# Waits per group in a spectral convolution, and a reordered linear attention, in a two-layer model on one core

## The diff under test

In the convolution, `back` waits for the products of each group in front of that group, where it waited for all eight first; from the second pass on, the wait for a free bank also stands in the first groups of the last, static pass. In attention, the roots of the next sequence's query norm and their scaling move one core step up, and the exponential with them, and `root_mean` moves ahead of `gate`; the key roots follow a step behind. The gate's projection stands in front of the output product of the sequence before. GpSimd no longer makes the decayed keys at five levels: it scales keys within blocks of four, and ScalarE copies the left halves of blocks of 4, 8, 16, 32 and 64 out and multiplies them by the decay of that many tokens in place, so that the array is decayed within a whole tile at the end. These ten operations are interleaved with the eight that normalise the next sequence's tokens, and stand ahead of the copies of v.

```diff
 # gpsimd, operands(b)
-TT(tiles(dk[:, :]), tiles(kk[:, :]), rpw[:, 1:P + 1]..., ALU.mult).then_inc(S["kend"], 1)
+TT(blocks(dk[:, :]), blocks(kk[:, :]), rpw[:, P + 1 - NEAR:P + 1]..., ALU.mult).then_inc(S["knear"], 1)
 TT(near[0], q[:, :], kk[:, :], ALU.mult).then_inc(S["qk"], 1)
...
-for l, h in enumerate(LEVELS):
-    ins = TT(kc[:, l, :].rearrange("p (n c) -> p n c", c=h), left(kk[:, :], h), rpw[:, P - h:P]..., ALU.mult)
-ins.then_inc(S["kc"], 1)
 # scalar
+def decayed(b, last):
+    per = 2 * NL - 1
+    for i in range(2 * NL):
+        l = NL - 1 - i // 2
+        h = LEVELS[l]
+        kept = kc[:, l, :].rearrange("p (n c) -> p n c", c=h)
+        if i:
+            act.wait_ge(S["actK"], per * b + i)
+        if i % 2 == 0:
+            ins = nc.scalar.copy(kept, left(dk[:, :], h))
+        else:
+            ins = nc.scalar.activation(left(dk[:, :], h), kept, ACT.Copy, scale=pw[:, h:h + 1])
+        ins.then_inc(S["actK" if i < per else "kend"], 1)
+        if not last and i < TILES:
+            new_token(b + 1, i)
 def operands(b, first, last):
+    act.wait_ge(S["knear"], b + 1)
...
+    decayed(b, last)
     act.wait_ge(S["v"], b + 1)
...
-    if not last:
-        new_tokens(b + 1, False)
 # scalar, core(b)
-            if k_ in (5, 6):
-                exponential(b + 1, k_ - 5)
+            if k_ in (4, 6):
+                exponential(b + 1, k_ // 2 - 2)
 # tensor, operands(b): vT, then g
-    elif not first:
-        gather_out(b - 1)
     for j in range(2):
         ins = mm(PS[:, b0 + j, :], k[Wn][:, :], xm[x_][...], start=True, stop=True)
     ins.then_inc(S[name], 1)
+if not first:
+    gather_out(b - 1)
 # tensor, core(b)
-    pe.wait_ge(S["kc"], b + 1)
+    pe.wait_ge(S["kend"], b + 1)
...
+        if k_ == 4 and not last:
+            roots(b + 1, 0, False)
         if k_:
             values(k_ - 1)
...
-        if k_ in (4, 5) and not last:
-            roots(b + 1, k_ - 4, False)
+        if k_ == 5 and not last:
+            roots(b + 1, 1, False)
 # vector, operands(b): the queries' decay by one token more
-    pw[:, 0:h]...
+    pw[:, 1:h + 1]...
 # vector, core(b)
         if k_ == 3:
+            if not last:
+                root_mean(stm, b + 1)
             gate(b)
-        if k_ == 4 and not last:
-            root_mean(stm, b + 1)
-        if k_ in (5, 6) and not last:
-            scaled(b + 1, k_ - 5)
+        if k_ in (4, 5) and not last:
+            scaled(b + 1, k_ - 4)
 # convolution, tensor
 def back(i):
-    pe.wait_ge(s_prod, NF * i + NF)
     for j, (cs_, kind) in enumerate(results):
+        if kind == 0:
+            pe.wait_ge(s_prod, NF * i + max(cs_) + 1)
         if j >= 4:
             pe.wait_ge(s_zc, 8 * i + j - 3)
-        elif not isinstance(i, int):
+        elif not isinstance(i, int) or i:
             pe.wait_ge(s_zc, 8 * (i - 1) + j + 5)
```

More of the change, by code:

```diff
@@ L509, in attention @@
         S = {n: m.sem(n) for n in (
-            "in lam ready shift xn res turned hs diff mix proj projc xvc ss ssv root rms rb qn exp "
-            "v vT g vc01 vc23 vc4 kt u Zs rzb nearp nearc vsb vTsb gsb vcsb ktsb qk kend kc qc qin near1 near23 um state rz rg "
+            "in lam knear actK ready shift xn res turned hs diff mix proj projc xvc ss ssv root rms rb qn exp "
+            "v vT g vc01 vc23 vc4 kt u Zs rzb nearp nearc vsb vTsb gsb vcsb ktsb qk kend qc qin near1 near23 um state rz rg "
             "scoreA scoreB maskA maskB maskC av att wo x2 dveM dveO dveC dveF").split()}
@@ L540, in operands @@
                     pool.wait_ge(S["exp"], 2 * b + 2)
-                    TT(tiles(dk[:, :]), tiles(kk[:, :]), rpw[:, 1:P + 1].unsqueeze(1).broadcast_to([P, TILES, P]),
-                       ALU.mult).then_inc(S["kend"], 1)
+                    TT(blocks(dk[:, :]), blocks(kk[:, :]), rpw[:, P + 1 - NEAR:P + 1].unsqueeze(1).broadcast_to([P, SEQ // NEAR, NEAR]),
+                       ALU.mult).then_inc(S["knear"], 1)
                     TT(near[0], q[:, :], kk[:, :], ALU.mult).then_inc(S["qk"], 1)
@@ L545, in operands @@
                         pool.wait_ge(S["scoreB"], KS * b)
-                    for l, h in enumerate(LEVELS):
-                        ins = TT(kc[:, l, :].rearrange("p (n c) -> p n c", c=h), left(kk[:, :], h),
-                                 rpw[:, P - h:P].unsqueeze(1).broadcast_to([P, SEQ // (2 * h), h]), ALU.mult)
-                    ins.then_inc(S["kc"], 1)
                     TT(tiles(qin[:, :]), tiles(q[:, :]), pw[:, 1:P + 1].unsqueeze(1).broadcast_to([P, TILES, P]), ALU.mult).then_inc(S["qin"], 1)
@@ L563, in _, with new_token @@
             def _(act):
[L564 to L570, removed]
+                def new_token(b, t):
+                    n = b * TILES + t
+                    ins = nc.scalar.activation(xn[:, t, :], H[:, n, :], ACT.Identity, bias=shift2[:, bass.ds(n, 1)], scale=rstd2[:, bass.ds(n, 1)])
+                    if t == TILES - 1:
+                        ins.then_inc(S["xn"], 1)
                 def residual(b):
@@ L603, in exponential @@
                     nc.scalar.activation(a[:, :], a[:, :], ACT.Exp, scale=k["rms"]).then_inc(S["exp"], 1)
-                def operands(b, first, last):
+                def decayed(b, last):
[13 more added lines that the diff above has]
+                            new_token(b + 1, i)
+                def operands(b, first, last):
+                    act.wait_ge(S["knear"], b + 1)
+                    if not first:
+                        act.wait_ge(S["scoreB"], KS * b)
+                    if not last:
+                        act.wait_ge(S["turned"], 2 * b + 2)
+                    decayed(b, last)
                     act.wait_ge(S["v"], b + 1)
@@ L656, in _ @@
                 act.wait_ge(S["shift"], 1)
-                new_tokens(0, True)
+                for t in range(TILES):
+                    new_token(0, t)
                 keep_turned(0)
@@ L934, in operands @@
                         ins = TT(qc[:, l, :].rearrange("p (n c) -> p n c", c=h), right(q[:, :], h),
-                                 pw[:, 0:h].unsqueeze(1).broadcast_to([P, SEQ // (2 * h), h]), ALU.mult)
+                                 pw[:, 1:h + 1].unsqueeze(1).broadcast_to([P, SEQ // (2 * h), h]), ALU.mult)
                     ins.then_inc(S["qc"], 1)
```

## The computation

```python
# attention, per sequence; 4 heads of 32 channels, lam: decay per key channel
q = exp(rmsnorm(xq @ Wq.T));  k = exp(rmsnorm(xk @ Wk.T))
v = xv_ @ Wv.T;               g = sigmoid(xg @ Wg.T)
def step(carry, inp):
    A, z = carry; qt, kt, vt = inp
    A = lam[None, :, :, None] * A + kt[..., None] * vt[..., None, :]
    z = lam[None] * z + kt
    return ((A, z), (einsum('bhi,bhij->bhj', qt, A), einsum('bhi,bhi->bh', qt, z)))
_, (S, Zs) = scan(step, (A0, z0), (qT, kT, vT))
x = x + (g * (S / Zs[..., None])) @ Wo.T
...
# convolution, per channel
U = rfft(u, n=2 * L, axis=1);  Kf = rfft(K, n=2 * L, axis=1)
Y = irfft(U * Kf.T[None, :, :], n=2 * L, axis=1)[:, :L, :]
return Y + u * D[None, None, :]
```

## The kernel as it stood

| | |
|---|---|
| median of 3 runs | 1650.28 us (1643.44 to 1654.49) |
| profiled execution, its own time | 1652.09 us |
| its span | 1650.3 us |
| TensorE matmul busy | 1311.1 us (79%) |
| VectorE busy | 1055.8 us (64%) |
| ScalarE busy | 612.8 us (37%) |
| GpSimd busy | 448.3 us (27%) |
| attention, one sequence | 57.6 to 60.2 us |
| convolution, in the span | 1224 to about 1470 us |

### One profiled run, no edit

How to read it: one execution, slowest core, us unless ns; L and a number is a source line. 1 busy time by engine, 2 the same in 40 slices (tenths; PEclk the granted TensorE clock), 3 DMA queues, 4 the chain that set the end, 5 groups by cost and what they waited for, 6 DMA issues and landing times. The chain is left out here.

```text
span 1650.3 us, 26246 instructions
## 1 busy us (share of the span) xinstructions
PE 1311.1 (79%) x9481; PEld 1029.9 (62%) x9481; DVE 1055.8 (64%) x2338; ACT 612.8 (37%) x1155; POOL 448.3 (27%) x300
## 2 busy tenths in 40 slices
PE   4637899889889869997499869975839898858886
PEld 3525777767667656772499858854738787744443
DVE  3838678778867843445899966674265767853443
ACT  2554555545445224433599613221110010013432
POOL 0005414525432400000000057888602422400111
PEclk9967898999989869998555559887969999978998
DMA  3000000000000001113100023336360000000101
GB/s 133 0 15 0 2 1 0 0 0 0 0 0 0 0 14 27 35 42 106 10 0 0 0 54 62 51 64 175 29 182 0 1 1 0 0 0 14 32 25 32
DMA packets 59993, 45.84 MB, mean 28 GB/s; under 512 B 13511, under 2 KB 54426, under 8 KB 58906
## 3 DMA queue, kind: packets, MB, share of 16 engines
q1 hardware_dynamic: 48644, 36.33, 7.2%
q0 software_dynamic: 11264, 8.66, 3.9%
q10 hardware_dynamic: 22, 0.01, 0.0%
HBM read 27.94 MB, written 17.04 MB: 27 GB/s over the span
## 5 line engine op out<-in xcount | busy, mean ns | idle before, releaser
L1539 POOL DMA_INDIRECT ex_sel<-rows,moe_lists x64 | 75.9, 1186 | 419.3 <-DVE moe_lists L1574 400.1
L1327 PE MATMUL banks<-moe_W,all_LM 128*128 (+1 forms) x512 | 117.2, 424 | 13.2 <-DVE all_LM L1424 13.2
L2367 PE MATMUL banks<-sc_YF,sc_inv 128*128 128x256 f32 x448 | 104.6, 398 | 23.8 <-POOL sc_YF L2405 23.8
L1327 PEld LDWEIGHTS banks<-moe_W,all_LM 128*128 128x128 f32 x512 | 112.3, 331 | 14.6 <-issue 10.8
L1466 POOL DMA_INDIRECT acc<-moe_y,moe_lists x64 | 108.5, 1695 | 31.6 <-issue 18.6
L2367 PEld LDWEIGHTS banks<-sc_YF,sc_inv 128*128 128x128 f32 x448 | 89.7, 201 | 38.7 <-issue 17.9
L984 DVE TENSOR_TENSOR at_pm<-banks,at_see 128x768 f32<-128x768 f32 x64 | 58.3, 952 | 76.4 <-PE banks L802 76.4
L2395 ACT COPY all_HX<-banks 128x512 f32<-128x512 f32 x32 | 18.8, 586 | 221.2 <-PE banks L2367 150.4
L802 PE MATMUL banks<-at_qc,at_kc 32*128 32x128 f32 x1280 | 80.9, 317 | 9.6 <-ACT at_pm L635 5.0
L802 PEld LDWEIGHTS banks<-at_qc,at_kc 32*128 32x128 f32 x1280 | 65.7, 207 | 31.2 <-DVE at_pm L984 9.0
L635 ACT COPY at_pm<-banks 32x128 f32<-32x128 f32 (+1 forms) x192 | 56.5, 295 | 75.8 <-PE banks L802 74.0
(11 more groups left out here) (512 smaller groups left out, 3233.3 us busy)
## 6 DMA issues: line engine op xcount, KB each, us to landing
tok_tok<-in_x SPq DMA_DIRECT2D x4, 1024.0 KB, 8.0
acc<-all_HX SPq DMA_DIRECT2D x16, 256.0 KB, 2.3
rows<-rl_xn SPq DMA_DIRECT2D x16, 256.0 KB, 2.4
ex_W<-in_L_ffn_W SPq DMA_DIRECT2D x16, 256.0 KB
out<-ff_yo SPq DMA_DIRECT2D x16, 256.0 KB, 2.2
all_LM<-in_c_fwd SPq DMA_DIRECT2D x1, 2816.0 KB, 10.3
sc_inv<-in_c_inv SPq DMA_DIRECT2D x1, 2816.0 KB, 10.0
ex_sel<-rows,moe_lists POOLq DMA_INDIRECT x64
```

The source lines that it names most:

```text
L1327: ins = nc.tensor.matmul(ps[u][:, q, :], R[u][:, P * q:P * q + P], W2[:, i * 4 + u, :, :].rearrange("p a b -> p (a b)"), start=True, stop= ...
L1539: nc.gpsimd.indirect_dma_start(sel[e % 2][:, c, :], None, rows, bass.IndirectOffsetOnAxis(ap=lists[:, e, c:c + 1], axis=0)).then_inc(s_gat ...
L2367: ins = nc.tensor.matmul(pz[j % 4][:, W_ * h:W_ * h + W_], inv[:, at[c, h] + mat, :], YF[:, c, src, :], start=(n == 0), stop=(n == 2 * len ...
```

## On the chip

The edit saved 3.2% of the run time.

The changed kernel took 1597.29 us (median of 4 runs, 1595.21 to 1598.01) against 1651.22 us (median of 4): a ratio of 0.968, 95% interval 0.966 to 0.969, or 54 us less. The forecast was 1606 us, with a range of 1588 to 1628.

The account below looks back on a forecast made before the run. TensorE was taken to bound each convolution pass, and its waits in convolution and attention were priced: 1650.3 - 20 (convolution) - 24 (attention: roots 18, gate and keys 6) = 1606 us, range 1588 to 1628.

Parts of the forecast that it names:

- The convolution's mechanism: Convolution's inverse parts: TensorE starts on the first products, the last comes in time; 0.7 to 2 us stay in three passes.
- the size: Convolution: 23.8 us of waiting for GpSimd's products in four inverse parts, less what stays in three passes; gain 20 us.
- The roots' step: Attention: the second roots' 2.2 us wait goes; scores, copies and key exponential come about 2.6 us earlier in seven sequences: 18 us.
- the account of the gate and the keys: Attention: gate projection fills the output product's wait, keys move to ScalarE with v copied in time; counted as 6 us.
- The first: Attention: the gate projection (1.88 us) fills the 1.24 us for which the output product waits; at most 10 us.
- The second part: Attention: ScalarE's ten copies and eight take about 9 us; v is copied by 262.3, TensorE needs it at 262.6.
- That nothing waited for GpSimd's key products: Attention: GpSimd's 10.6 us of key products leave, but nothing waited for them, as the scores begin at 280.0.

## Looking back

### Why the prediction was right in sum, and where its steps missed

**Main cause.** Two edits made nearly all of the 54 us. The convolution's waits per group alone, put on the kernel before, took 1623.0 us against 1652.1, 29.1 us less; the roots and their scaling one step up alone took 1631.4 us, 20.7 us less. Together that is 49.8 us. The forecast of 1606 us gave 20 us to the convolution, 18 us to the roots and 6 us to the gate and the keys; the time came to 1597.3.

**The convolution's mechanism held.** It was forecast that TensorE would start the inverse on the first products, that the last product would come in time, and that 0.7 to 2 us would stay in three passes because a bank waits for ScalarE's copy, which waits for VectorE's statistics. In the trace after, no wait on products is left of the 23.8 us, and the three remaining waits are 0.67, 2.21 and 2.20 us.

**The step that failed there was the size: the clock was left out.** The sum counted waiting alone. Before, the three inverse parts that followed a wait of 6.5 to 7.2 us ran at a mean granted clock of 0.91, a mixture of the two levels of 1.2 and 2.4 GHz, and took 26.7 to 26.8 us instead of 24.4. With the waits gone two of the three run at a mean of 1.00. This is 4.8 us, and 2.9 us more lie in the start of the last layer, at 0.73 instead of 0.67. With the 18.7 us of removed waiting (23.8 less 5.1) that makes 26.4 us, and with this edit alone the stage became 26.6 us shorter. The Trainium skill, "TensorE: Matmul & The Clock Gate", section "What's actually happening", says that the clock follows how busy TensorE has recently been; the trace agrees for the waits of 6.5 us and more. For short waits the length of the last one alone does not decide it: in the kernel after, the work behind a wait of 2.2 us ran at 0.89 in the third pass and at 1.00 in the fourth.

**The roots' step held**, at 18 us forecast and 20.7 us measured when it was done alone; putting it back in the changed kernel cost 20.8 us. What it left out is a collision. In the loop's sequences VectorE's decayed queries now ran beside two products of GpSimd and took 6.60 us instead of 3.1, and TensorE waited 1.70 and 1.22 us for VectorE. The roots did not create it: the kernel before has it in one of its later sequences, and the trace with only the convolution changed in three. Those three, with the old attention at a clock of 0.97 to 1.00, took 58.9 to 59.5 us; with the roots moved, sequences of the same kind at the same clock took 56.4 to 56.5. So the move gave 2.4 to 3.0 us in each, about the 2.2 us of the removed wait. Over the whole loop the granted clock rose from 0.92 (0.94 in the trace with only the convolution changed) to 0.99, while the 2.9 us of waits for VectorE now came in every sequence; the forecast had neither.

**The step that failed in the attention was the account of the gate and the keys, 6 us.** It had two parts. The first said that the output product waits 1.24 us in every sequence, which the gate's projection would fill, at most 10 us. That was read from one sequence. In the kernel before, four of the seven later sequences had that wait, 0.92 to 1.30 us, 4.4 us in all; the end of the last sequence, where no gate follows, waits 2.60 us more.

The second part said that the copy of v would be done by the time TensorE needs it. ScalarE's chain took the 9.0 us that were estimated (246.92 to 255.91). But TensorE, rid of its wait and begun sooner after the key exponential, was ready 1.3 to 2.5 us earlier after that exponential than forecast, and the copy came 0.5 us later. So TensorE waited 1.6 to 2.9 us for v in six of eight sequences, 7.42 in the first and 0.71 in the last: 22.9 us, where it had waited 7.0 us for the attention product. The copy of v now sets the pace. The product of the left values (the matmuls that read `at_xvc`) begins 14.0 us after the start of the key exponential in each of the six middle sequences, and again 14.0 us with the gate put back. In the kernel before it began after 14.7 us in four sequences and after 12.3 to 12.5 us in the three with the short scan.

So the gate's move shows no gain: with it undone the ratio to the kernel before was 0.965, against 0.968. With v copied after the fourth decay step the kernel took 1586.5 us, 10 us better than the change. What the two moves are worth together the times do not settle. The changed kernel without the roots' move took 1618.1 us and the convolution's edit alone 1623.0, with overlapping intervals. If it was near the 6 us of the forecast, that was luck, since neither of the two reasons given for it held.

**That nothing waited for GpSimd's key products** was true of the keys and missed their side effect: they hold up the GpSimd products behind them, which then run beside VectorE's queries. With the keys back on GpSimd the kernel took 1599.5 us, no different from the change. In three of eight sequences the queries on VectorE then took 6.6 us instead of 3.08, and TensorE waited 1.6 to 3.1 us for them, in place of its waits for v. The Trainium skill, "SBUF — State Buffer", section "Who interferes with whom", says that a VectorE instruction with two SBUF inputs contends with a GpSimd instruction that reads SBUF. The trace agrees: the queries and their decay factors both lie in SBUF, and the five products took 3.09 us in the changed kernel, with no GpSimd product beside them, and 6.60 us where the roots alone were moved, with two beside them.

In the changed kernel two sequences take 56.8 us and four 55.2. The difference is TensorE's clock: behind the wait for v the product of the left values took 6.33 us at 0.73 in the two and 4.70 us at 1.00 in the four. Why the clock fell behind two of four waits of 2.85 to 2.87 us and not behind the others is open. So is why the untouched stages lost 4.4 us between the two traces. The same attention code took 516.4 us in the trace before and 519.6 us in the trace with only the convolution changed, so differences of a few microseconds also come without a change.

### What to carry to other kernels

When a wait on the bounding engine goes, count the clock with it: look at the granted clock of the stretch behind the wait, and price that work at the clock of a stretch that had no such wait. When a filler and a new chain are placed around the same point, compare the time at which each engine reaches that point, not the old waits; here waits of about 1.2 us in four sequences gave way to waits of 1.6 to 2.9 us in six. Before you multiply a wait by the number of rounds, look it up in every round. Work that nothing waits for can still cost, by slowing what runs beside it on another engine; see whether a neighbour's time has two values, as 3.1 and 6.6 us here.

### What the runs showed of the hardware that was not expected

Four groups have more than one length, by what runs beside them. VectorE's five decayed-query products took 3.1 us with nothing of GpSimd's beside them. Where they took 6.60 us beside two GpSimd products of 2.4 us each, the median of the five was 0.68 us, as without GpSimd, and the longest 2.50 us, so a single instruction then lasted about as long as a whole GpSimd product.

VectorE's scan took 2.62 or 4.21 us in the last seven sequences of the kernel before. GpSimd's product of queries and keys took 4.35 us where the scan was short and 2.35 us where it was long, so one of the two engines paid 1.6 to 2 us each time. With the roots alone moved, the scan was short and the product long in all seven. GpSimd's product of the decayed queries shows the same in the kernel before: in two sequences it took 5.4 us and VectorE's five products 3.1 us, in another 2.41 and 6.60 us.

ScalarE's strided copy of 128x512 elements took 0.60 us and the same with a factor per partition 0.71 us, where GpSimd's key products of that size took 2.0 us on average (1.26 to 3.26).
